# Expert token rows loaded in quarters of 32 partitions and turned by VectorE in 32x32 blocks

## The chip, the cores and the metric

One core of a Trainium2 chip runs the whole program. The metric is the device time of one execution in microseconds (us); less is better.

## The reference

A cross-attention block is followed by four transformer layers (attention, then a mixture of experts) on 16 sequences of 112 tokens, width 256, all in float32. The part that matters here is the mixture of experts, cut down:

```python
def moe(x, wr, wg, wu, wd):            # E = 8 experts, K = 2 of them for each token, FF = 512
    probs = softmax(x @ wr)
    topv, topi = top_k(probs, 2)
    comb = weights_of(topv / sum(topv), topi)
    out = 0
    for e in range(8):
        h = silu(x @ wg[e]) * (x @ wu[e])
        out += comb[..., e:e + 1] * (h @ wd[e])
    return out
# each layer: x = clip(x + attention(rms(x)));  x = clip(x + moe(rms(x)))
```

## The kernel before, in words

The expert stage of a layer works on tokens sorted by expert. GpSimd scatters each token row (256 values, then four more columns with factors of that row) to its two places in `sorted_x`, a tensor in device memory. There are 35 tiles of 128 rows in a layer (`NT = 35`, `SLOT = 128`), each of one expert; 140 in the four layers. A tile T uses the buffers of its parity u.

For one tile:

- SP loads 128 rows of 1040 bytes into `xe[u]`, one row in each partition (`load_tile`, L405). It waits first until the factors of tile T-2 have been copied (`m_r`), since they leave the same buffer.
- TensorE turns the 128x256 tile with two transposes into PSUM (`turn_tile`, L853). ScalarE copies them to `xeT[u]` with the norm's weight as a factor (`copy_tile`, L1218).
- VectorE copies the two factor columns out of `xe[u]` into `er` (`copy_factors`, L1741).
- TensorE multiplies `xeT` with the gate and the up weights (`up`, L859, 2 products of 512 columns each). Each float32 product shows as two matmuls in the trace.
- ScalarE takes a tanh of the gate with a row factor (L1228), and VectorE makes the hidden tile with two instructions (`hidden`, L1747 and L1749). Its end is the semaphore `m_h`.
- TensorE turns the hidden tile with four transposes (`turn_hidden`, L868), ScalarE copies it (L1234), and TensorE multiplies it with the down weights (`down`, L878).
- VectorE copies the result from PSUM to `ye[u]` (`copy_result`, L1756, semaphore `m_y`), and SP stores it (`store_tile`, L409).

The order on each engine is written out by hand, one tile behind another:

- TensorE, tile T: gate product of T, `turn_hidden(T-1)`, up product of T, `turn_tile(T+1)`, `down(T-1)`. `down(T-1)` waits for `copy_result(T-2)`.
- VectorE, tile T: `hidden(T)`, `copy_factors(T+1)`, `copy_result(T-1)`. In the last nine tiles of a layer that isn't the last, work of the next layer follows (rotations, rows of the residual).
- ScalarE, tile T: tanh of T, copy of the hidden of T-1, `copy_tile(T+1)`.
- SP, for T = 2i + u: `load_tile(T+2)`, `store_tile(T-1)`. In the first four tiles a piece of the next layer's weights (L358) or of a residual (L422) stands between them.

Tiles 0 to 5 are written out, so that their rows are constants. Later ones stand in loops of two tiles with a register (on SP the loop of loads 8 to 33), so that SP computes the address of each DMA, and the wait values, in registers. The first two tiles are loaded and turned while the attention of the last sequences still runs.

A TensorE transpose reads `xe` as `(m k) -> k m`: with k of 2, feature 2m + k comes to partition m of half k. The semaphores count on through all layers.

Of the kernel before, what the change touches and what calls it, by code (L numbers as in the profile page):

```python
# [111 lines left out]
def xattn_ffn(nc, x, ctx_1024, w_sim, b_sim, W_qv, b_qv, ln1_w, ln2_w, wq, wk, wv, wo, wr, wg, wu, wd, const, out):  # L112
    with ExitStack() as stack:
# [62 lines left out]
        xe = [sb(f"xe{u}", [128, DX])[:, :] for u in range(2)]  # L176
# [81 lines left out]
        ld_xe = [sem(f"ld_xe{i}") for i in range(2)]  # L258
        st_ye = [sem(f"st_ye{i}") for i in range(2)]
# [20 lines left out]
        m_tx, m_g, m_u, m_th, m_dn, moe_done = (sem(n) for n in ("m_tx", "m_g", "m_u", "m_th", "m_dn", "moe_done"))  # L280
# [32 lines left out]
        def _(sp):  # L313
# [76 lines left out]
            def layer_io(l, last):  # L390

                sp.wait_ge(st_res, 16)
                sp.wait_ge(moe_done, l + 1)
                expert_weights(l)
                if not last:

                    sp.wait_ge(p_sc, l * 32 + 4 * (NP - 2) + 4)
                    raw_weights(l + 1)

                def load_tile(T, u, peeled=False):  # L400
                    if not peeled:
# [24 lines left out]
                sp.wait_ge(scattered[0], (l + 1) * 16 * PARTS[0][1] * TOPK)  # L426
                load_tile(0, 0, True)
                load_tile(1, 1, True)
                if not last:

                    sp.wait_ge(p_v, l * NP + NP)
                    value_weights(l + 1)

                def pair(i, first=False, pieces=False):
                    for u in range(2):
                        load_tile(i * 2 + u + 2, u)
                        if pieces:
                            between(i * 2 + u)
                        if not (first and u == 0):
                            store_tile(i * 2 + u - 1, 1 - u)  # L440

                pair(0, first=True, pieces=True)
                pair(1, pieces=True)
                for i in range(2, WHOLE // 2 - 1):
                    pair(i)

                sp.wait_ge(scattered[1], (l + 1) * 16 * (B - PARTS[0][1]) * TOPK)
                alone(sp)
                with sp.Fori(WHOLE // 2 - 1, NT // 2 - 1) as i:
                    pair(i)  # L450
                load_tile(NT - 1, 0)
                for T in range(NT - 4, NT):
                    store_tile(T, T % 2)
                    if last and T == NT - 3:
# [198 lines left out]
        def _(pe):  # L653
# [129 lines left out]
            def layer(l, last_layer):  # L783
# [64 lines left out]
                def turn_tile(T, u, n, bank=5):  # L848
                    pe.wait_ge(ld_xe[u], l * 16 * TILES[u] + n * 16)
                    if not (isinstance(T, int) and T < 2):  # L850
                        pe.wait_ge(m_xT, l * NT + T)
                    for k in range(KD):
                        last = pe.transpose(ps[:, bank, k * SLOT:k * SLOT + SLOT],  # L853
                                            xe[u][:, 0:D].rearrange("p (m k) -> p k m", k=KD)[:, k], ident)
                    last.then_inc(m_tx, 1)

# [52 lines left out]
                def iteration(b):  # L909
                    g, odd = b // 2, b % 2  # L910
                    more = g + 1 < NP
                    if b:
# [5 lines left out]
                        if b == B - 1:  # L918
                            pe.wait_ge(m_xT, l * NT + 1)
# [8 lines left out]
                        if b == B - 1:  # L928
                            pe.wait_ge(m_xT, l * NT + 2)
# [14 lines left out]
                    else:  # L944
# [3 lines left out]
                        elif more:  # L948
                            heads_of(l, g + 1, 2, 0)
                        else:  # L950
                            up(0, 0, e0, wg_s, 0, m_g)
# [20 lines left out]
                    else:  # L972
                        pe.wait_ge(a_exp, l * 32 + 2 * b + 2)
                        if odd:
                            up(1, 1, e1, wg_s, 2, m_g)
                        else:
                            for T in range(2):
                                turn_tile(T, T, 1, 1 + T)
# [13 lines left out]
                def tile(T, u, n, first=False, early=False, end=False, count=False):  # L992
# [16 lines left out]
                    if not end:  # L1009
                        turn_tile(T + 1, 1 - u, n)  # L1010
# [83 lines left out]
        def _(act):  # L1094
# [89 lines left out]
            def layer(l, last_layer):  # L1184
# [37 lines left out]
                def tanh(T, u):  # L1222
                    act.wait_ge(m_g, l * NT + T + 1)
                    act.wait_ge(m_r, l * NT + T + 1)
# [11 lines left out]
                def iteration(b):  # L1236
# [25 lines left out]
                    if b == B - 2:  # L1262
                        copy_tile(0, 0, 1)
                        copy_tile(1, 1, 2)
                    if b == B - 1:
                        tanh(0, 0)
# [30 lines left out]
                def tile(T, u, first=False, ahead=False, end=False):  # L1297
                    tanh(T, u)
# [7 lines left out]
                    if not end:  # L1306
                        copy_tile(T + 1, 1 - u)
# [8 lines left out]
                tile(1, 1, first=True)  # L1316
                tile(2, 0)
                tile(3, 1)
                gate_exponents(1)
                with act.Fori(2, AHEAD // 2) as i:  # L1320
                    tile(i * 2, 0)
                    tile(i * 2 + 1, 1)

                for T in range(AHEAD, NT):
                    tile(T, T % 2, ahead=not last_layer, end=(T == NT - 1))
# [62 lines left out]
        def _(dve):  # L1388
# [133 lines left out]
            def layer(l, last_layer):  # L1522
# [156 lines left out]

                def gates(h):  # L1680
# [8 lines left out]
                for b in range(B):  # L1689
# [36 lines left out]
                    if b:  # L1726
                        top_two(b - 1)
                    if l == 0 and b == 0:
# [61 lines left out]
                copy_factors(0, 0)  # L1790
                hidden(0, 0)
                copy_factors(1, 1)
# [119 lines left out]
```

## Time and profile before

| | |
|---|---|
| runs shown | 2009.73, 2013.04, 2022.99 us (median 2013.04) |
| profiled execution | 2012.12 us |
| its span, first to last instruction | 2010.3 us |
| TensorE busy | 1913.8 us, 95% of the span |
| VectorE busy | 1183.2 us, 59% |
| ScalarE busy | 1008.4 us, 50% |
| GpSimd busy | 538.1 us, 27% |
| granted TensorE clock, mean | 0.982 of full speed |
| DMA | 88760 packets, 149.39 MB |

How to read it: busy time is a union of an engine's instructions, without registers, branches, semaphores and the issuing of DMAs. Matmuls are pipelined, so a busy TensorE may still have room. The time of an execution lies a little above its span. In a timeline a DMA of SP stands with the time that SP took to issue it, not with its transfer.

### The profile page before, as it was taken

To read this page: it belongs to the slowest core of one execution; us is meant where nothing else is said; L and a number is where in the kernel's file an instruction comes from. 1 tells how busy PE (TensorE), PEld (TensorE's weight loads), DVE (VectorE), ACT (ScalarE), POOL (GpSimd) and SP (SyncE) were. 2 spreads that over 40 slices of the span, in tenths; PEclk is the share of its full clock that TensorE was granted. 3 is DMA by queue.
4 is the path that set the end of the run, shared out by engine and by line. 5 is a ranking of instruction groups with operands and counts; after the bars stand their busy time and mean duration, and the time that the engine had idled before them with its cause. 6 is when DMAs were issued, how large, how long until landed. Compare 5 with 4: busy or idle time off the path is not lost.

```text
span 2010.3 us, 36294 instructions
## 1 busy us (share of the span) xinstructions
PE 1913.8 (95%) x11088; PEld 1417.5 (71%) x11089; DVE 1183.2 (59%) x2901; ACT 1008.4 (50%) x3741; POOL 538.1 (27%) x704
## 2 busy tenths in 40 slices
PE   7999999989999999989999999989999999989994
PEld 5887888656677887656667888656667888756662
DVE  4676778533357888543357878643356878643345
ACT  4547776522336776623336777623235776723231
POOL 3652123230022333340022332440022323420023
PEclk9999999989999999999999999989999999999997
DMA  6323311121112330221121330221121330131123
GB/s 165 114 66 112 115 64 53 54 75 42 57 53 85 116 106 15 75 84 45 53 59 64 133 112 7 78 83 48 42 71 57 115 138 6 48 99 45 42 73 101
DMA packets 88760, 149.39 MB, mean 74 GB/s; under 512 B 13346, under 2 KB 64244, under 8 KB 88500
## 3 DMA queue, kind: packets, MB, share of 16 engines
q1 hardware_dynamic: 74664, 112.85, 17.9%
q0 software_dynamic: 13568, 34.27, 5.7%
q8 instruction: 82, 1.34, 0.3%
q14 instruction: 66, 0.54, 0.1%
q10 hardware_dynamic: 380, 0.38, 0.1%
HBM read 105.87 MB, written 41.59 MB: 73 GB/s over the span
## 4 chain that ended last, share of the span: by engine, by line
PE 73%; DVE 9%; ACT 8%; issue 4%; POOL 3%; another core or an unknown queue 2%; DMA 1%; SPq 0%; POOLq 0%; DVEq 0%; ACTq 0%
PE ps L859 24%; PE ps L878 12%; PE ps L749 7%; ACT parena L1179 7%; PE ps L829 6%; PE ps L805 3%; PE ps L779 3%; PE ps L868 3%; PE ps L794 3%; POOL qk L547 2%; PE ps L757 2%; PE ps L731 2%; DVE rmax L1519 2%; DVE rope L1499 2%
## 5 line engine op out<-in xcount | busy, mean ns | idle before, releaser
L859 PE MATMUL ps<-arena,xeT 128*128 x1120 | 534.8, 600 | 6.9 <-ACT xeT L1218 6.9
L1179 ACT ACTIVATE parena<-ps,nmax 112x112 f32<-112x112 f32 x1024 | 344.7, 386 | 107.1 <-DVE nmax L1520 107.1
L859 PEld LDWEIGHTS ps<-arena,xeT 128*128 128x128 f32 x1120 | 205.5, 194 | 152.3 <-issue 145.2
L547 POOL TENSOR_TENSOR qk<-qk,rope 128x448 f32<-128x448 f32 x128 | 146.4, 1144 | 561.9 <-DVE rope L1503 559.0
L878 PE MATMUL ps<-arena,tarena 128*128 x1120 | 273.0, 388 | 21.4 <-issue 20.2
L1228 ACT ACTIVATE parena<-ps,er 128x512 f32<-128x512 f32 x140 | 96.2, 687 | 389.4 <-PE ps L859 358.5
L749 PE MATMUL ps<-xnT,wqk_s 128*128 128x224 f32 x1280 | 274.0, 357 | 0.0
L526 POOL DMA_INDIRECT y_in<-sorted_y,pos x114 | 111.5, 978 | 584.5 <-DMA sorted_y<-tarena 442.7
L1179 ACT ACTIVATION_READ_ACCUMULATOR parena<-ps,nmax 112x1 f32 x1024 | 245.6, 240 | 0.0
L878 PEld LDWEIGHTS ps<-arena,tarena 128*128 128x128 f32 x1120 | 208.2, 195 | 46.8 <-issue 23.2
L829 PE MATMUL ps<-wo_s,oT 128*112 128x256 f32 x1024 | 237.9, 385 | 1.3 <-issue 1.3
L749 PEld LDWEIGHTS ps<-xnT,wqk_s 128*128 128x128 f32 x1280 | 233.1, 191 | 3.7 <-ACT parena L1179 1.4
L1747 DVE SCALAR_TENSOR_TENSOR parena<-parena,ps 128x512 f32<-128x512 f32 x140 | 96.0, 686 | 199.1 <-ACT parena L1228 182.3
L829 PEld LDWEIGHTS ps<-wo_s,oT 128*112 128x112 f32 x1024 | 175.8, 177 | 42.9 <-issue 2.0
L1218 ACT ACTIVATE xeT<-ps,ln2T 128x128 f32<-128x128 f32 x280 | 87.2, 364 | 184.6 <-PE ps L853 153.8
L1519 DVE TENSOR_REDUCE rmax<-ps 112x8 f32<-112x896 f32 x128 | 138.9, 1085 | 56.6 <-PE ps L779 56.3
L577 POOL DMA_INDIRECT sorted_x<-x_sb,pos_x x128 | 129.8, 1014 | 108.1 <-DVE pos_x L1678 72.7
L1756 DVE COPY tarena<-ps 128x256 f32<-128x256 f32 x140 | 59.3, 424 | 158.6 <-PE ps L878 155.3
L1188 ACT ACTIVATE tarena<-ps 112x448 f32<-112x448 f32 x256 | 130.5, 580 | 41.6 <-PE ps L794 34.3
L1529 DVE TENSOR_TENSOR parena<-parena,rrec 112x896 f32<-112x896 f32 x128 | 139.7, 1092 | 4.4
L1192 ACT ACTIVATE oT<-ps 128x448 f32<-128x448 f32 x128 | 69.4, 544 | 131.5 <-PE ps L805 131.1
L794 PE MATMUL ps<-cst,parena 112*112 112x112 f32 x1024 | 120.8, 260 | 8.7 <-DVE parena L1529 4.8
(185 smaller groups left out, 2729.8 us busy)
## 6 DMA issues: line engine op xcount, KB each, us to landing
xe<-sorted_x SPq DMA_DIRECT2D x140, 130.0 KB
sorted_y<-tarena SPq DMA_DIRECT2D x140, 128.0 KB
arena<-in_L_ffn_wg_dram SPq DMA_DIRECT2D x32, 512.0 KB, 3.7
arena<-in_L_ffn_wu_dram SPq DMA_DIRECT2D x32, 512.0 KB, 4.6
arena<-in_L_ffn_wd_dram SPq DMA_DIRECT2D x32, 512.0 KB, 5.5
arena<-in_ctx_dram SPq DMA_DIRECT2D x15, 375.0 KB
sorted_x<-tarena POOLq DMA_DIRECT2D x8, 568.8 KB, 4.5
qk<-in_L_ffn_wq_dram SPq DMA_DIRECT2D x4, 1024.0 KB
```

The source lines that it names most:

```text
L526: pool.indirect_dma_start(out=y_in[:, b % 2, k, :], out_offset=None, in_=sorted_y[0:FIRST * SLOT, :] if b < PARTS[0][1] else sorted_y, in_ ...
L547: pool.tensor_tensor(q, q, rope[m % 2][:, :], ALU.add).then_inc(g_rope, 1)
L577: pool.indirect_dma_start(out=sorted_x if h == 0 else sorted_x[0:HROWS - WHOLE * SLOT, :], out_offset=bass.IndirectOffsetOnAxis(ap=pos_x[: ...
L749: last = pe.matmul(ps[:, bank, x * TN:x * TN + TN], wqk_s[:, k, n, :], xnT[:, g % 2, k, :], start=(k == 0), stop=(k == KD - 1))
L794: last = pe.transpose(ps[0:S, 4 + j, i * S:i * S + S], prob[:, p * 8 + j * 4 + i, :], ident[0:S, 0:S])
L829: last = pe.matmul(ps[0:S, 6, 0:D], oT[:, p, i * S:i * S + S], wo_s[:, 4 * p + i, :], start=(p == 0 and i == 0), stop=(p == 1 and i == 3))
L859: last = pe.matmul(ps[:, bank, :], xeT[u][:, k, :], w[:, bass.ds(e * 1024 + k * 512, 512)], start=(k == 0), stop=(k == KD - 1))
L878: last = pe.matmul(ps[:, 6, u * D:u * D + D], hidT[:, c, :], wd_s[:, bass.ds(e * 1024 + c * D, D)], start=(c == 0), stop=(c == 3))
L1179: last = act.activation(prob[:, n, :], ps[0:S, bank, h * S:h * S + S], ACT.Exp, bias=nmax[:, b % 2, n:n + 1], scale=SCALE, accum_out=rsum[ ...
L1188: act.activation(probT[:, unit, :], ps[0:S, 4 + unit % 2, 0:GN], ACT.Copy).then_inc(a_pt, 1)
L1519: step(dve.tensor_reduce(rmax[:, hs].rearrange("p (n h) -> p n h", n=2), heads(b, p), AX_X, ALU.max))
L1529: dve.tensor_tensor(prob[:, hs, :], prob[:, hs, :], bc(rrec[:, hs], 2, [S, 8, S]), ALU.mult).then_inc(d_norm, 1)
```

## The change

- `xe[u]` is 256 columns wide. A tile is loaded by four DMAs (quarters), one for each set of 32 partitions. Quarter c takes columns 64c to 64c+63 of all 128 rows: row 32r + j goes to partition 32c + j, at columns 64r to 64r+63. So each partition gets four runs of 256 bytes.
- VectorE turns the whole tile by one transpose instruction in blocks of 32x32, from `xe[u]` to `xeT[u]`, feature 2m + k again on partition m of half k. `m_r` now counts these turns. `turn_tile(T+2)` stands behind `hidden(T)` and ahead of `copy_result(T-1)`; it waits for the four quarters and for the up product of T, the last reader of `xeT[u]`.
- ScalarE multiplies `xeT[u]` with the norm's weight in place.
- The two factor columns of each row are loaded straight into `er` by a fifth DMA (8 bytes in each partition), queued on SP behind `store_tile(T-1)`. It waits for `hidden(T)`, the last reader of `er[:, u]`. The tanh waits for this load.
- TensorE's transposes, `copy_factors` and the semaphore `m_tx` are gone. The first two tiles are turned by VectorE during sequence 14 of the attention.

```diff
-        xe = [sb(f"xe{u}", [128, DX])[:, :] for u in range(2)]
+        xe = [sb(f"xe{u}", [128, D])[:, :] for u in range(2)]
...
                         sp.wait_ge(m_r, l * NT + T - 1)
                         alone(sp)
-                    sp.dma_start(xe[u], sorted_x[bass.ds((NT - 1) * SLOT - T * SLOT, SLOT), :]).then_inc(ld_xe[u], 16)
+                    for c in range(4):
+                        src = sorted_x[bass.ds((NT - 1) * SLOT - T * SLOT, SLOT), 64 * c:64 * c + 64]
+                        sp.dma_start(xe[u][32 * c:32 * c + 32, :].rearrange("j (r x) -> j r x", r=4),
+                                     src.rearrange("(r j) x -> j r x", r=4)).then_inc(ld_xe[u], 16)
+
+                def load_factors(T, u, peeled=False):
+                    if not peeled:
+
+                        sp.wait_ge(m_h, l * NT + T - 1)
+                        alone(sp)
+                    sp.dma_start(er[:, u, :], sorted_x[bass.ds((NT - 1) * SLOT - T * SLOT, SLOT), D + 1:D + 3]).then_inc(ld_er[u], 16)
...
-                load_tile(0, 0, True)
-                load_tile(1, 1, True)
+                for u in range(2):
+                    load_tile(u, u, True)
+                for u in range(2):
+                    load_factors(u, u, True)
...
                         if not (first and u == 0):
                             store_tile(i * 2 + u - 1, 1 - u)
+                        load_factors(i * 2 + u + 2, u)
...
-                    if not end:
-                        turn_tile(T + 1, 1 - u, n)
...
-                def copy_tile(T, u, bank=5):
-                    act.wait_ge(m_tx, l * NT + T + 1)
+                def scale_tile(T, u):
+                    act.wait_ge(m_r, l * NT + T + 1)
                     alone(act)
                     for k in range(KD):
-                        last = act.activation(xeT[u][:, k, :], ps[:, bank, k * SLOT:k * SLOT + SLOT], ACT.Copy,
-                                              scale=ln2T[:, bass.ds(l, 1), k])
+                        last = act.activation(xeT[u][:, k, :], xeT[u][:, k, :], ACT.Copy, scale=ln2T[:, bass.ds(l, 1), k])
...
+                def turn_tile(T, u, n):
+
+                    dve.wait_ge(ld_xe[u], l * 64 * TILES[u] + n * 64)
+                    if not (isinstance(T, int) and T < 2):
+                        dve.wait_ge(m_u, l * NT + T - 1)
+                    alone(dve)
+                    dve.transpose(xeT[u][:, :, :].rearrange("p k (r j) -> p k r j", r=4),
+                                  xe[u].rearrange("p (r i k) -> p k r i", r=4, k=KD)).then_inc(m_r, 1)
...
-                def copy_factors(T, u):
-
-                    dve.wait_ge(m_tx, l * NT + T + 1)
-                    dve.tensor_copy(er[:, u, :], xe[u][:, D + 1:D + 3]).then_inc(m_r, 1)
...
                     hidden(T, u)
-                    copy_factors(T + 1, 1 - u)
+                    if not (isinstance(T, int) and T + 2 >= NT):
+                        turn_tile(T + 2, u, n - u + 2)
```

## Rows read from the trace of the kernel before

**Rows 1.** The page: busy time of the engines; share of the chain by engine.

```profile
PE 1913.8 (95%) x11088; PEld 1417.5 (71%) x11089; DVE 1183.2 (59%) x2901; ACT 1008.4 (50%) x3741; POOL 538.1 (27%) x704
...
PE 73%; DVE 9%; ACT 8%; issue 4%; POOL 3%; another core or an unknown queue 2%; DMA 1%; SPq 0%; POOLq 0%; DVEq 0%; ACTq 0%
```

**Rows 2.** Chain of waits, 440 to 452 us: start, length (us), engine, line, count.

```profile
440.39 0.22 PE ps L853 x2
440.61 1.73 PE ps L878 x8
442.34 1.72 PE ps L859 x4
444.06 0.47 PE ps L868 x4
444.52 1.72 PE ps L859 x4
```

**Rows 3.** Windows: length, busy us of PE, PEld, DVE, ACT, POOL; granted clock.

```profile
440.00:480.00 40.00, 40.00 (x153) 25.74 (x152) 12.90 (x28) 12.16 (x28) 0.00 (x0) 1.00 0.15 43
...
415.00:432.00 17.00, 9.68 (x25) 5.85 (x24) 5.08 (x13) 1.91 (x4) 12.79 (x33) 0.70 0.28 86
155.00:160.00 5.00, 3.44 (x26) 3.12 (x27) 3.38 (x6) 2.80 (x8) 1.75 (x2) 1.00 0.63 236
```

**Rows 4.** Timeline of SP from tile 6's store: start, issue time (us), line.

```profile
443.07 0.35 SPq L409 DMA_DIRECT2D sorted_y<-tarena  x1
444.24 0.35 SPq L405 DMA_DIRECT2D xe<-sorted_x  x1
448.93 0.35 SPq L409 DMA_DIRECT2D sorted_y<-tarena  x1
449.69 0.34 SPq L405 DMA_DIRECT2D xe<-sorted_x  x1
```

**Rows 5.** Timeline of SP where rows are constants; loads of several runs per partition.

```profile
803.49 0.60 SPq L350 DMA_DIRECT2D qk<-in_L_ffn_wq_dram  x1
...
858.39 0.36 SPq L405 DMA_DIRECT2D xe<-sorted_x  x1
858.79 0.60 SPq L358 DMA_DIRECT2D wo_s<-in_L_ffn_wo_dram  x1
```

**Rows 6.** Timeline of VectorE in one tile: start, length, idle time before.

```profile
446.36 0.75 DVE L1749 SCALAR_TENSOR_TENSOR parena<-parena,er,ps 128x512 f32<-128x512 f32 x1 [0.86 <-PE ps L859]
447.03 0.16 DVE L1741 COPY er<-xe 128x2 f32<-128x2 f32 x1
448.33 0.42 DVE L1756 COPY tarena<-ps 128x256 f32<-128x256 f32 x1 [1.14 <-PE ps L878]
```

**Rows 7.** DMA strip from 449.6 to 451.6 us, 40 slices: GB/s, packets, queue share.

```profile
GB/s 0 0 0 102 225 307 328 369 348 369 287 184 103 0 0 0 0 0 0 0 21 104 83 62 146 104 270 270 395 354 271 312 167 84 21 0 0 0 0 0
DMA packets 288, 0.26 MB, mean 132 GB/s; under 512 B 32, under 2 KB 288, under 8 KB 288
...
q1 hardware_dynamic: 288, 0.26, 44.5%
```

**Rows 8.** Groups by form, VectorE: busy us, mean ns of one, idle before.

```profile
L1499 DVE STREAM_SHUFFLE rope<-ps 128x448 f32<-128x448 f32 x160 | 106.2, 664 | 1.3 <-issue 0.7
...
L1756 DVE COPY tarena<-ps 128x256 f32<-128x256 f32 x140 | 59.3, 424 | 158.6 <-PE ps L878 155.3 <-issue 2.2 <-DVE oh_b L1558 0.9
...
L1535 DVE TENSOR_SCALAR x_sb<-x_sb 112x256 f32<-112x256 f32 x64 | 18.8, 294 | 2.2
```

**Rows 9.** Timeline of SP: stores of tiles 29 and 30, first layer.

```profile
581.26 0.35 SPq L409 DMA_DIRECT2D sorted_y<-tarena  x1
...
588.63 0.35 SPq L409 DMA_DIRECT2D sorted_y<-tarena  x1
```

**Rows 10.** Timeline, SP and VectorE, where the first layer's expert stage begins.

```profile
367.04 0.80 SPq L405 DMA_DIRECT2D xe<-sorted_x  x2
...
373.29 1.09 DVE L1519 TENSOR_REDUCE rmax<-ps 112x8 f32<-112x896 f32 x1 [2.56 <-PE ps L779]
```

More of the change, by code:

```diff
@@ L258, in xattn_ffn @@
         ld_xe = [sem(f"ld_xe{i}") for i in range(2)]
+        ld_er = [sem(f"ld_er{i}") for i in range(2)]
         st_ye = [sem(f"st_ye{i}") for i in range(2)]
@@ L278, in xattn_ffn @@
             "d_rope", "d_max", "d_norm", "d_wo", "d_lg", "d_x", "d_yr", "d_oh", "d_rt", "d_pos", "d_te", "d_out", "d_gate"))
-        m_tx, m_g, m_u, m_th, m_dn, moe_done = (sem(n) for n in ("m_tx", "m_g", "m_u", "m_th", "m_dn", "moe_done"))
+        m_g, m_u, m_th, m_dn, moe_done = (sem(n) for n in ("m_g", "m_u", "m_th", "m_dn", "moe_done"))
         m_xT, m_tanh, m_hT = (sem(n) for n in ("m_xT", "m_tanh", "m_hT"))
@@ L453, in layer_io @@
                     store_tile(T, T % 2)
+                    if T == NT - 4:
+                        load_factors(NT - 1, 0)
                     if last and T == NT - 3:
@@ L846, in layer @@
                 wr_l = wr_s[:, bass.ds(l, 1), :, :].rearrange("p a k e -> p (a k) e")
[L848 to L855, printed above, removed]
                 def up(T, u, e, w, bank, done):
@@ L917, in iteration @@
                             pe.wait_ge(d_rope, l * 40 + g * LOADS + LOADS - 1)
-                        if b == B - 1:
-                            pe.wait_ge(m_xT, l * NT + 1)
                         scores(l, b, 0)
@@ L927, in iteration @@
                             pe.wait_ge(d_rt, l * 2 + 1)
-                        if b == B - 1:
-                            pe.wait_ge(m_xT, l * NT + 2)
                         scores(l, b, 1)
@@ L950, in iteration @@
                         else:
+                            pe.wait_ge(m_xT, l * NT + 1)
                             up(0, 0, e0, wg_s, 0, m_g)
@@ L974, in iteration @@
                         if odd:
+                            pe.wait_ge(m_xT, l * NT + 2)
                             up(1, 1, e1, wg_s, 2, m_g)
-                        else:
-                            for T in range(2):
-                                turn_tile(T, T, 1, 1 + T)
                     if b == RANK_STEP:
@@ L1262, in iteration @@
                     if b == B - 2:
-                        copy_tile(0, 0, 1)
-                        copy_tile(1, 1, 2)
+                        scale_tile(0, 0)
+                        scale_tile(1, 1)
                     if b == B - 1:
-                        tanh(0, 0)
+                        tanh(0, 0, 1)
                     if b:
@@ L1295, in early, with tile @@
                             copy_in(n, 1, 1, 5, 256)
-                def tile(T, u, first=False, ahead=False, end=False):
-                    tanh(T, u)
+                def tile(T, u, n, first=False, ahead=False, end=False):
+                    tanh(T, u, n)
                     if first:
@@ L1306, in tile @@
                     if not end:
-                        copy_tile(T + 1, 1 - u)
+                        scale_tile(T + 1, 1 - u)
                     if ahead:
@@ L1315, in layer @@
                 copy_hidden(0)
-                tile(1, 1, first=True)
-                tile(2, 0)
-                tile(3, 1)
+                tile(1, 1, 1, first=True)
+                tile(2, 0, 2)
+                tile(3, 1, 2)
                 gate_exponents(1)
                 with act.Fori(2, AHEAD // 2) as i:
-                    tile(i * 2, 0)
-                    tile(i * 2 + 1, 1)
+                    tile(i * 2, 0, i + 1)
+                    tile(i * 2 + 1, 1, i + 1)
                 for T in range(AHEAD, NT):
-                    tile(T, T % 2, ahead=not last_layer, end=(T == NT - 1))
+                    tile(T, T % 2, T // 2 + 1, ahead=not last_layer, end=(T == NT - 1))
                 if not last_layer:
@@ L1727, in layer @@
                         top_two(b - 1)
+                    if b == B - 2:
+                        turn_tile(0, 0, 1)
+                        turn_tile(1, 1, 1)
                     if l == 0 and b == 0:
@@ L1788, in pair @@
                     tile(i * 2 + 1, 1, i + 1)
-                copy_factors(0, 0)
                 hidden(0, 0)
-                copy_factors(1, 1)
+                turn_tile(2, 0, 2)
                 add_attention(B - 1)
```

4 lines of the change are left out of this document (2 added, 2 removed).

## The prediction, made before the changed kernel was run

> **What bounds the kernel now.** I read the page's first and fourth part, then the chain of waits and the windows of a stretch in the expert stage, then the timelines of SP and VectorE there, last the DMA strip. TensorE is busy 95% of the span and carries 73% of the chain [rows 1]; no other engine comes near. In the expert stage the chain is TensorE alone: one tile is two transposes (L853, 0.22 us), the down product (1.73), the gate product (1.72), four transposes of the hidden (0.47) and the up product (1.72), together 5.86 us [rows 2], and in 40 us TensorE is never idle at a granted clock of 1.00 [rows 3]. SP and VectorE follow this beat: a store every 5.86 us [rows 4]. In each layer the 21 stores of tiles 7 to 27 come at that distance, in the last layer those of 28 to 33 too; in the other layers tiles 28 to 33 carry work of the next layer and take about 7.4 us [rows 9]. SP spends most of a tile waiting at the store, for the result's copy on VectorE; that wait is slack today.
>
> **What goes.** L853's pair, 0.22 to 0.23 us of the chain per tile [rows 2]. If TensorE stayed the bound, a tile would take 5.63 us.
>
> **What is added, and where.** VectorE gets one transpose of 128x256 per tile in place of a copy of the factors; SP gets four DMAs more per tile (four quarters and the factors in place of one load). ScalarE reads SBUF where it read PSUM, in an engine that is idle half of the tile: nothing. These stand in a new order, and the order is the point:
> - VectorE: hidden(T), turn(T+2), copy_result(T-1), hidden(T+1), turn(T+3), copy_result(T).
> - SP: store(T-1), factors(T+2), the four quarters of load(T+3), store(T).
>
> store(T-1) waits for copy_result(T-1); the quarters of T+3 are queued behind it; turn(T+3) waits for them on VectorE; copy_result(T) stands behind turn(T+3), and store(T) waits for that. So there is a closed loop with one tile in it: the tile can't be shorter than the sum round it, whatever TensorE needs. Before, the load was queued behind the same store, but who waited for it was L853 on TensorE, well after it had landed, and no VectorE instruction stood behind it. hidden(T) needs nothing of this loop and TensorE runs on until down(T+1), which waits for copy_result(T): the stall then shows there.
>
> **The loop's sum**, from the end of one copy_result to the end of the next:
> 1. Store: the copy ends at 448.75 (448.33 + 0.42) [rows 6], the store starts at 448.93 and takes 0.35 [rows 4]: 0.53.
> 2. Factors: in this loop a DMA with a computed row starts 0.41 after the one ahead of it (449.28 to 449.69) and takes 0.34 [rows 4]: 0.75. Their wait, for hidden(T), is over by then.
> 3. The loop's branch, now every second tile between store and load (443.42 to 444.24, 0.82 in place of 0.41) [rows 4], then between factors and load: 0.20 on average.
> 4. Quarters. Preparation: 0.41 for the first, about 0.35 for each other, which computes its row again but has no semaphore to wait for; where rows are fixed, the gap is 0.04 (858.75 to 858.79) [rows 5]. Issue: one run per partition takes 0.34 [rows 4]. A load of several runs per partition takes 0.60 (four runs of 1 KB on 64 partitions; also 0.60 for two runs after a long idle time) [rows 5]. A quarter has four runs on 32 partitions, so I take the 0.60; the other end is 0.34. Sum: 1.01 + 3 x 0.95 = 3.86.
> 5. Landing. A load issued at 449.69 moves its last bytes near 451.35: the strip from 449.6 has slices of 0.05 us, and the second hump ends in the 35th [rows 7]. That is 1.32 after the issue's end, 0.75 of it bytes moving. The last quarter has a fourth of the bytes: 0.76 to 1.32, I take 1.0.
> 6. The turn. No row shows this operation. Below it lies a plain VectorE instruction on 112x256 in SBUF (294 ns), above it the shuffle across partitions of 128x448 (664 ns); the copy of 128x256 takes 424 [rows 8]. I take 0.42, by its equal number of elements. Releases and gaps: 0.1.
> 7. copy_result: 0.42.
>
> 0.53 + 0.75 + 0.20 + 3.86 + 1.0 + 0.42 + 0.1 + 0.42 = **7.28 us**. This is more than 5.63, and more than the 5.86 of today. The ends: with issue 0.34, fixed-row gaps for three quarters (say 0.12 each), landing 0.76 and a turn of 0.29 it is 5.2, under TensorE's need; with landing 1.32, turn 0.66 and 0.1 more for a register of the new wait it is 7.9.
>
> **The total.** Loads with computed rows go to tiles 8 to 33, so the loop holds copies 6 to 30. 21 steps in each of 4 layers and 3 more in the last (28 to 30) stand at 5.86 today: 87 x (7.28 - 5.86) = +124 us. In the other layers' tiles of 7.4 us [rows 9] the loop just fits. Those, and the last tiles, gain 0.23 on some 25 places: -6. At the start of the stage the two loads of 0.80 us together [rows 10] become eight quarters and two small ones. With fixed rows the eight take some 8 x 0.64 = 5.1 from 367.04 on, the last landing near 373.2; the turn of tile 1 then ends near 373.6, where VectorE's maximum started at 373.29 [rows 10]. That maximum is on the chain: with the four transposes gone from TensorE there (0.46), +2 over four layers. The first five tiles have fixed rows and the weights' pieces on SP: their loop is 5 to 6 us, about what they take. Sum: 2012.1 of the profiled execution + 124 - 6 + 2 = **2132 us**. That execution lies 1 us under the median of the runs (2013.0), so the two are one base.
>
> **A rule that speaks against the change.** The strip shows 288 packets (32 of them under 512 B, the completions) taking 44.5% of 16 engines for 2 us [rows 7]: 49 ns for one; the loads' runs were 1040 B and become 256 B, which no row isolates. The Trainium skill, page "DMA: Bandwidth & Descriptors", section "Specifications", asks for at least 512 B, since below this the engine "does read-modify-write". By it this would be the small-run rival below, near 2180 in place of 2132.
>
> **Rivals.**
> - *SP keeps up* (ends faster). Place: the same loop. If the quarters issue in 0.34 each and don't compute their row again, the loop falls under 5.63 and TensorE stays the bound. The point that decides: from the end of copy_result to the last quarter's issue end at most about 3.7 us (I sum 5.34). Gain: 0.23 x some 112 tiles = 26: 1986 us. For it: SP waits most of a tile today, and most one-run issues are 0.34. Against: the four-run rows, and a preparation of 0.41 that each DMA here shows. Chance 0.10.
> - *Cheap issue, full preparation.* Quarters at 0.34, all else as summed: the loop is 6.24, 87 x 0.38 = +33, less 4: 2041 us. For it: the equal transfers of one run. Against: the same rows of 0.60. Chance 0.17.
> - *The clock falls.* The loop leaves TensorE idle 1.65 us in one place of each tile. A stretch with 1.56 us idle of 5 kept a granted clock of 1.00; one with 7.3 us idle of 17 had 0.70, so some 10 us at 1.2 GHz in place of 2.4 [rows 3]. If every second tile ran at the lower level, it would take 11.3, the mean with 5.63 is 8.5: 87 x 1.2 more, 2236 us. For it: the gap comes in every tile. Against: the equal gap that cost nothing. Chance 0.06.
> - *Small runs are slow.* If a run of 256 B takes as long as two of today's packets, 0.1 us, a quarter's eight per engine take 0.79 in place of the 0.19 that I scaled. The quarters come 0.95 apart, so only the last shows: landing 1.55, loop 7.83, 87 x 0.55 = +48: 2180 us. Against: nothing but the absence of a row. Chance 0.07.
>
> **How the numbers follow.** The loop as summed: 0.60, 2132, with its own bounds (6.4 to 7.9) 2055 to 2190. About 1% is what a measurement of this kernel tells from no change, so 1993 to 2033. Faster: the first rival, 0.10. Within 1%: loops of 5.7 to 6.1, something over half of the cheap-issue case: 0.10. Slower: the rest, 0.80. The range leaves out most of the first rival and of the clock case: 2005 to 2210.
>
> **What would show it.** Right: L853 gone and TensorE's share of the span below 90%; in the middle of a layer stores 7.0 to 7.6 us apart; SP with hardly a wait at the store; VectorE's turn idle some 4 to 5 us before, ended by the DMA of xe; TensorE idle before L878, ended by VectorE's L1756 (its number shifted); 0.9 to 1.0 us from quarter to quarter. Wrong in size: quarters of 0.34 or 0.05 apart. Wrong in the step: stores at 5.63 with SP still waiting, and the turn never idle for xe.

## The result, and the profile after

The changed kernel takes 2041.28 us (median of 10 runs, 2031.43 to 2051.05) against 2016.94 for the kernel before on the same chip (10 runs): a ratio of 1.0129, 95% interval 1.0099 to 1.0159. The forecast was 2132. The direction came, and about a fifth of the size: the profiled execution is 2036.52 us where that of before was 2012.12, so +24.4 us instead of +120.

The page of the changed kernel, as [rows 1]: busy time by engine, the chain by engine, then two groups of instructions (busy us and mean ns of one, idle time before it and what ended that).

```profile
PE 1903.1 (94%) x10808; PEld 1371.6 (67%) x10809; DVE 1206.5 (59%) x2901; ACT 1013.8 (50%) x3741; POOL 536.7 (26%) x704
...
PE 45%; SPq 13%; issue 11%; DVE 11%; DMA 10%; ACT 5%; POOL 2%; another core or an unknown queue 2%; DVEq 1%; POOLq 0%; ACTq 0%
...
L885 PE MATMUL ps<-arena,tarena 128*128 x1120 | 280.2, 394 | 46.9 <-issue 22.9
...
L1685 DVE STREAM_TRANSPOSE xeT<-xe 128x256 f32<-128x256 f32 x140 | 62.3, 445 | 407.0 <-DMA xe<-sorted_x 402.9
```

TensorE's share of busy time hardly moved, but its share of the chain fell from 73% to 45%. What grew in its place are the members of the loop: SP's queue, issue, VectorE and the DMA. The turns together wait 403 us for the DMA of `xe`. A share of busy time alone would have hidden all of this.

In the loop of tiles, SP's timeline of the changed kernel, as [rows 4] (start, issue time; x4 is the four quarters together, from the first issue's start to the last one's end):

```profile
475.68 0.38 SPq L420 DMA_DIRECT2D sorted_y<-tarena  x1
476.31 0.35 SPq L416 DMA_DIRECT2D er<-sorted_x  x1
477.06 1.85 SPq L408 DMA_DIRECT2D xe<-sorted_x  x4
481.43 0.37 SPq L420 DMA_DIRECT2D sorted_y<-tarena  x1
482.05 0.35 SPq L416 DMA_DIRECT2D er<-sorted_x  x1
483.14 0.84 SPq L408 DMA_DIRECT2D xe<-sorted_x  x2
```

VectorE there, as [rows 6] (in brackets the idle time before it):

```profile
475.11 0.39 DVE L1763 COPY tarena<-ps 128x256 f32<-128x256 f32 x1
...
480.49 0.45 DVE L1685 STREAM_TRANSPOSE xeT<-xe 128x256 f32<-128x256 f32 x1 [3.62 <-DMA xe<-sorted_x]
480.88 0.37 DVE L1763 COPY tarena<-ps 128x256 f32<-128x256 f32 x1
```

And TensorE's down product in that tile:

```profile
475.76 1.99 PE L885 MATMUL ps<-arena,tarena 128*128 x8 [0.26 <-DVE tarena L1763]
```

The loop can be read off row by row, from the end of one `copy_result` (475.50) to the end of the next (481.25): release 0.18, store 0.38, gap 0.25, factors 0.35, gap 0.40, quarters 1.85, from the last quarter's issue end (478.91) to the turn's start 1.58, turn to copy 0.39, copy 0.37. Sum 5.75. Where the loop's branch lies between factors and quarters (482.40 to 483.14) the gap is 0.74 in place of 0.40, so the mean is about 5.92. That is hardly above the 5.86 of [rows 2]: TensorE needs less than before, but in the middle of the first layer about every second down product comes some 0.2 us late, as here.

The chain of waits of the changed kernel shows what a further quarter costs (start, length, what):

```profile
477.06 0.33 SPq L408
477.39 0.05 issue
...
477.57 0.33 SPq L408
```

An issue is 0.33 and the preparation 0.18: 0.51 from quarter to quarter, not 0.95. Nor is it mainly the preparation that spaces them. Where the rows are constants, as for tile 2, SP computes nothing and the gaps are 0.04, but each quarter behind the first then takes 0.43 to issue, and the four take nearly as long:

```profile
372.62 1.77 SPq L408 DMA_DIRECT2D xe<-sorted_x  x4
```

Counted from the ends of `copy_result` of both traces, the 24.4 us come from these stretches (four layers together): up to tile 0 +4.2, tiles 0 to 6 +2.3, tiles 6 to 22 +13.9 (a step of 5.94 in the first layer and of 6.10 to 6.16 in the others), tiles 22 to 27 +16.0 (steps of 6.43 to 6.76), tiles 27 to 30 -6.7, tiles 30 to 34 -4.7, the end -0.6. The others' longer step in the middle is on SP: in the second layer factors and quarters lie 0.47 or, with the branch, 0.95 apart, in the first 0.40 or 0.74. In tiles 22 to 27 GpSimd gathers rows (L542). SP, then GpSimd, of the changed kernel in one such tile:

```profile
559.83 0.38 SPq L420 DMA_DIRECT2D sorted_y<-tarena  x1
560.45 0.35 SPq L416 DMA_DIRECT2D er<-sorted_x  x1
561.20 2.78 SPq L408 DMA_DIRECT2D xe<-sorted_x  x4
```

```profile
561.38 0.92 POOL L542 DMA_INDIRECT y_in<-sorted_y,pos  x1 [13.23 <-DVE x_sb L1472]
```

The four quarters took 2.78 in place of 1.85 while the gather was being issued. In the last layer no quarters of these tiles were stretched so, but one landing was: behind two gathers, issued at 1963.87 and 1965.11, the turn came 3.7 us after the last quarter's issue end (1966.12), and that step took 8.47:

```profile
1969.85 0.45 DVE L1685 STREAM_TRANSPOSE xeT<-xe 128x256 f32<-128x256 f32 x1 [4.63 <-DMA xe<-sorted_x]
```

That is not all of the 16.0: in each layer one of these tiles also lost 0.3 to 0.9 us on SP between its store and its quarters, for which the trace shows no cause.

### The profile page after: what moved, and what is told of

It is laid out like the page before. It is cut to its first block, busy times and chain, and to the rows that moved or that the text cites. A ratio compares the mean times of both kernels' runs of the same rounds, so it can differ in the third digit from the quotient of the medians.

```text
span 2034.7 us, 37264 instructions
## 1 busy us (share of the span) xinstructions
PE 1903.1 (94%) x10808; PEld 1371.6 (67%) x10809; DVE 1206.5 (59%) x2901; ACT 1013.8 (50%) x3741; POOL 536.7 (26%) x704
## 4 chain that ended last, share of the span: by engine, by line
PE 45%; SPq 13%; issue 11%; DVE 11%; DMA 10%; ACT 5%; POOL 2%; another core or an unknown queue 2%; DVEq 1%; POOLq 0%; ACTq 0%
DMA xe<-sorted_x 9%; PE ps L765 9%; PE ps L845 8%; SPq L408 7%; PE ps L866 5%; ACT parena L1179 4%; PE ps L821 4%; PE ps L810 4%; PE ps L795 4%; PE ps L885 2%; DVE tarena L1763 2%; SPq L420 2%; PE ps L773 2%; SPq L416 2%
## 5 line engine op out<-in xcount | busy, mean ns | idle before, releaser
L885 PE MATMUL ps<-arena,tarena 128*128 x1120 | 280.2, 394 | 46.9 <-issue 22.9
L1685 DVE STREAM_TRANSPOSE xeT<-xe 128x256 f32<-128x256 f32 x140 | 62.3, 445 | 407.0 <-DMA xe<-sorted_x 402.9
L542 POOL DMA_INDIRECT y_in<-sorted_y,pos x114 | 111.5, 978 | 604.0 <-DMA sorted_y<-tarena 452.3
L1218 ACT ACTIVATE xeT<-xeT,ln2T 128x128 f32<-128x128 f32 x280 | 96.8, 395 | 59.9 <-DVE xeT L1685 57.7
L810 PEld LDWEIGHTS ps<-cst,parena 112*112 112x112 f32 x1024 | 106.1, 133 | 26.7 <-issue 10.0
```

The source lines that it names most:

```text
L810: last = pe.transpose(ps[0:S, 4 + j, i * S:i * S + S], prob[:, p * 8 + j * 4 + i, :], ident[0:S, 0:S])
L885: last = pe.matmul(ps[:, 6, u * D:u * D + D], hidT[:, c, :], wd_s[:, bass.ds(e * 1024 + c * D, D)], start=(c == 0), stop=(c == 3))
```

## The experiments

The theory after this result: the loop through SP and VectorE sets the tile, with its DMA issues as the price. The rivals: VectorE's turn costs by itself; short runs land slowly; or the splitting of the load costs apart from any loop. A time is compared only with runs of the kernel before from the same chip. The first four runs shared a chip (before: 2019.0 us), the next four another (before: 2032.45), then two shared one (before: 2016.55), and the last two had one run each on another (before: 2033.09, one run).

**The load queued ahead of the store.** In the SP pair, with one more load ahead of the stage:

```diff
+                load_tile(2, 0)
...
-                        load_tile(i * 2 + u + 2, u)
+                        if not (held and u == 1):
+                            load_tile(i * 2 + u + 3, 1 - u)
...
                             store_tile(i * 2 + u - 1, 1 - u)
```

> The changed kernel, but SP issues the quarters of a tile ahead of the store that stood ahead of them (load of T+3 before store of T-1). Loop theory: from copy_result to copy_result by way of SP there are now two tiles in place of one, so the sum round the loop (about 5.95 us) is spread over two and no longer counts. TensorE sets the tile: 5.63 us in place of 5.95 to 6.15, some 0.98 to 0.99 of the kernel before (1980 to 2000 us), and VectorE's turn waits for its DMA hardly at all. Rival (the count): 512 runs of 256 bytes, 128 of 8 bytes and four more DMAs slow the tile wherever they are queued; then the tile stays near 6.0 us and the time near 2040.

1978.53 us, ratio 0.9788 (0.9743 to 0.9833); a tile takes 5.63 in all four layers. VectorE and SP:

```profile
474.57 0.44 DVE L1686 STREAM_TRANSPOSE xeT<-xe 128x256 f32<-128x256 f32 x1
475.64 0.42 DVE L1764 COPY tarena<-ps 128x256 f32<-128x256 f32 x1 [0.63 <-PE ps L886]
```

```profile
472.25 1.85 SPq L408 DMA_DIRECT2D xe<-sorted_x  x4
476.24 0.37 SPq L420 DMA_DIRECT2D sorted_y<-tarena  x1
476.87 0.35 SPq L416 DMA_DIRECT2D er<-sorted_x  x1
```

The quarters now go out some 4 us ahead of the store behind which they stood. The turn has no idle time before it, and the copy waits for TensorE again. Every DMA and every VectorE instruction of the change is still there: what cost time is their order. The gathers are there too, and one stretches a load as before (it is issued at 556.57):

```profile
556.75 2.62 SPq L408 DMA_DIRECT2D xe<-sorted_x  x4
```

Yet tiles 22 to 27 take 5.61 to 5.62 in all layers, so out of the loop the overlap costs nothing. This version is faster than both kernels.

**The turn queued behind the copy.** The same loop cut on the other engine:

```diff
                     hidden(T, u)
-                    if not (isinstance(T, int) and T + 2 >= NT):
-                        turn_tile(T + 2, u, n - u + 2)
...
                     copy_result(T - 1, 1 - u, n)
+                    if not (isinstance(T, int) and T + 2 >= NT):
+                        turn_tile(T + 2, u, n - u + 2)
```

> The changed kernel, but VectorE turns tile T+2 behind copy_result(T-1), not ahead of it; SP is as in the change. Loop theory: copy_result, and so the store, no longer stands behind the turn that waits for the load; the way from copy_result(T-1) by SP, the quarters, the turn of T+3, hidden(T+2) to copy_result(T+1) is about 7.5 us, but for two tiles. Tile 5.63 us, time within 0.5% of the run with the sooner load. Rival (the count of DMAs and runs): near 2040, as nothing of the transfers changes.

1992.83 us, 0.9855 (0.978 to 0.993), the tile again 5.63:

```profile
476.08 0.42 DVE L1763 COPY tarena<-ps 128x256 f32<-128x256 f32 x1 [0.99 <-PE ps L885]
476.42 0.43 DVE L1685 STREAM_TRANSPOSE xeT<-xe 128x256 f32<-128x256 f32 x1
```

Two cuts at different places free the same time, so it was a loop, and not the price of one member. The time is 0.7% above that of the sooner load, where at most 0.5% was expected, but the intervals of the two overlap. In the profiled executions this one falls back by 8.1 and 7.5 us in the second and third layer before their tile 0. There, around the last attention steps, its granted clock was 0.66 (825 to 835 us) and 0.50 (1287 to 1297), and in the sooner load it stayed at 1.00. Why it fell in this run alone is not shown.

**Eight DMAs per load.** Each quarter in two halves of 16 partitions:

```diff
-                        sp.dma_start(xe[u][32 * c:32 * c + 32, :].rearrange("j (r x) -> j r x", r=4),
-                                     src.rearrange("(r j) x -> j r x", r=4)).then_inc(ld_xe[u], 16)
+                        src = src.rearrange("(r j) x -> j r x", r=4)
+                        for h in range(2):
+                            j0 = 32 * c + 16 * h
+                            sp.dma_start(xe[u][j0:j0 + 16, :].rearrange("j (r x) -> j r x", r=4),
+                                         src[16 * h:16 * h + 16]).then_inc(ld_xe[u], 16)
```

> The changed kernel with each quarter issued as two DMAs of 16 partitions: the same bytes and the same runs, four more DMAs in a tile. Loop theory: each added DMA puts its 0.50 us (0.32 issue and 0.18 preparation, as the quarters show) into the loop, so the tile goes from about 6.05 to 8.0 us wherever the loop holds; with 24 tiles or more of each layer, 175 to 230 us more than the change, about 2220 to 2270. Rival (the runs, not the issues, are what costs): bytes and runs are the same, so the time stays within 1% of the change's 2041.

2267.18 us, 1.1233 (1.1189 to 1.1277); a tile takes 7.88 to 8.05, the mean of tiles 6 to 22 in each layer. SP, VectorE, TensorE, and a window of 100 us (busy us of PE, PEld, DVE, ACT, POOL; granted clock):

```profile
507.03 3.85 SPq L411 DMA_DIRECT2D xe<-sorted_x  x8
```

```profile
504.54 0.45 DVE L1688 STREAM_TRANSPOSE xeT<-xe 128x256 f32<-128x256 f32 x1 [6.00 <-DMA xe<-sorted_x]
```

```profile
505.56 2.64 PE L888 MATMUL ps<-arena,tarena 128*128 x8 [2.24 <-DVE tarena L1766]
508.00 2.96 PE L869 MATMUL ps<-arena,xeT 128*128 x4
```

```profile
460.00:560.00 100.00, 81.69 (x249) 46.88 (x248) 25.15 (x48) 23.33 (x50) 0.00 (x0) 0.91 0.16 33
```

Four more issues add 3.85 - 1.85 = 2.0 us to the loop, and the tile grows by 1.8 to 1.9, with the stall where the prediction put it, at the down product. In addition the granted clock falls to 0.91: after an idle 2.24 us the down product took 2.64 in place of 1.99 and the next product 2.96. The changed kernel itself kept its clock:

```profile
440.00:560.00 120.00, 117.21 (x403) 68.25 (x401) 42.23 (x81) 37.67 (x82) 3.77 (x4) 1.00 0.22 48
```

**The kernel before, with its load in four DMAs** of 32 whole rows:

```diff
-                    sp.dma_start(xe[u], sorted_x[bass.ds((NT - 1) * SLOT - T * SLOT, SLOT), :]).then_inc(ld_xe[u], 16)
+                    for c in range(4):
+                        src = sorted_x[bass.ds((NT - 1) * SLOT - T * SLOT, SLOT), :]
+                        sp.dma_start(xe[u][32 * c:32 * c + 32, :], src[32 * c:32 * c + 32, :]).then_inc(ld_xe[u], 16)
```

> The kernel before with its load of a tile cut into four DMAs of 32 partitions, whole rows of 1040 bytes: SP issues three more DMAs per tile, and TensorE turns as before. Loop theory: SP's time is hidden, since no engine's copy stands behind the load in a loop of one tile: the kernel before within 0.5%, tile 5.86 us. Rival (the issues cost by themselves): 105 more DMAs in a layer at 0.5 us would be 1% to 10% more.

2034.99 us, 1.0087 (1.0065 to 1.011), which misses the expectation, though the tile in the middle stays at 5.86. All of it arises at the stage's start. SP, TensorE and VectorE there, as [rows 10]:

```profile
367.07 3.86 SPq L407 DMA_DIRECT2D xe<-sorted_x  x8
```

```profile
372.33 0.51 PE L855 MATMUL ps<-cst,xe 128*128 128x128 f32 x2 [1.65 <-DMA xe<-sorted_x]
372.76 2.86 PE L807 MATMUL ps<-tarena,v_s 112*64 112x448 f32 x8
```

```profile
377.37 1.09 DVE L1521 TENSOR_REDUCE rmax<-ps 112x8 f32<-112x896 f32 x1 [6.68 <-PE ps L781]
```

The two first tiles now need eight issues, and TensorE waits for them in the midst of the attention, so VectorE's maximum starts 4.1 us later than in [rows 10]. Part of that is the clock: from 372.5 to 375 us 0.64 was granted, and the product behind the wait took 2.86, in the kernel before 1.72. In the changed kernel it is VectorE that waits for these loads (1.08 us), and the maximum starts at 373.31.

**The kernel before, four DMAs only for tiles 2 to 34**, the first two in one as they were:

```diff
-                    sp.dma_start(xe[u], sorted_x[bass.ds((NT - 1) * SLOT - T * SLOT, SLOT), :]).then_inc(ld_xe[u], 16)
+                    src = sorted_x[bass.ds((NT - 1) * SLOT - T * SLOT, SLOT), :]
+                    for c in range(1 if peeled else 4):
+                        rows_c = slice(0, SLOT) if peeled else slice(32 * c, 32 * c + 32)
+                        sp.dma_start(xe[u][rows_c, :], src[rows_c, :]).then_inc(ld_xe[u], 16)
```

> The kernel before with four DMAs of 32 partitions for tiles 2 to 34 of a layer, and one DMA for the two tiles that are loaded during the attention. The run with four DMAs everywhere took 0.87% more, and its profile has all of it in one place, where TensorE waits for tile 1 at the stage's start. If that is the place, this run is within 0.4% of the kernel before; if the added issues cost by themselves, it keeps most of the 0.87%.

2032.62 us, 0.9993 (0.997 to 1.0016). So 33 of 35 loads in four DMAs cost nothing where no loop goes through them; the 0.9% was the start alone.

**Whole runs.** The changed kernel with quarters of 32 whole rows (1 KB per partition in place of four times 256 bytes):

```diff
-                        src = sorted_x[bass.ds((NT - 1) * SLOT - T * SLOT, SLOT), 64 * c:64 * c + 64]
-                        sp.dma_start(xe[u][32 * c:32 * c + 32, :].rearrange("j (r x) -> j r x", r=4),
-                                     src.rearrange("(r j) x -> j r x", r=4)).then_inc(ld_xe[u], 16)
+                        src = sorted_x[bass.ds((NT - 1) * SLOT - T * SLOT, SLOT), 0:D]
+                        sp.dma_start(xe[u][32 * c:32 * c + 32, :], src[32 * c:32 * c + 32, :]).then_inc(ld_xe[u], 16)
```

> The changed kernel with each quarter loaded as 32 whole rows of 1 KB (columns 0 to 255) in place of 128 runs of 256 bytes: same bytes, same number of DMAs, a fourth of the runs. The turn then gives the experts rows in a wrong arrangement, so the layers compute with other values; the work is the same. Loop theory: a quarter's issue and preparation stay at 0.50 us, so only the landing (1.58 us from the end of the last issue to the turn) can change the loop. If short runs are what makes it 1.58, it falls toward the 1.0 to 1.3 of a whole load, the tile to about 5.65 to 5.75 and the time to 2010 to 2025; if they are not, the time stays within 0.5% of the change, ratio 1.008 to 1.018.

2048.54 us, 1.0081 (1.0055 to 1.0107). SP and VectorE:

```profile
473.65 1.85 SPq L408 DMA_DIRECT2D xe<-sorted_x  x4
```

```profile
476.96 0.45 DVE L1684 STREAM_TRANSPOSE xeT<-xe 128x256 f32<-128x256 f32 x1 [3.50 <-DMA xe<-sorted_x]
```

The issue is the same 1.85. From its end (475.50) to the turn it is 1.46 in place of 1.58, and the tiles of 6 to 22 are 0.06 to 0.13 shorter: runs a quarter as long cost about 0.1 us of a tile. The Trainium skill, page "DMA: Bandwidth & Descriptors", section "Specifications", asks for 512 B or more. In this kernel the difference is that 0.1. The strip of the changed kernel from 478.5 to 480.5 us has 432 packets, all under 512 B:

```profile
q1 hardware_dynamic: 432, 0.10, 31.3%
```

That is 23 ns for one, where [rows 7] gave 49 for about four times the bytes. So a byte does take longer in short runs, but a short packet is not as dear as a long one.

**The factors behind the quarters.** On SP the factors of the tile ahead stand behind its quarters, no longer between store and quarters:

```diff
                         if not (first and u == 0):
+                            load_factors(i * 2 + u + 1, 1 - u)
                             store_tile(i * 2 + u - 1, 1 - u)
-                        load_factors(i * 2 + u + 2, u)
...
```

> The changed kernel with the factors of a tile queued on SP behind the quarters, so that a store is followed by the quarters at once. No DMA is added or taken away. Loop theory: the 0.60 us of the factors (0.35 issue, 0.25 preparation) leave the loop, which falls from 5.75 and 6.15 to about 5.15 and 5.55, under TensorE's 5.63: tile 5.63, ratio to the kernel before 0.98 to 0.99. Rival (number of DMAs and runs): nothing changes, ratio 1.01.

2010.62 us, 0.9893 (0.9856 to 0.993); mean steps of 5.52 to 5.63 in tiles 6 to 22, but of 5.80 to 6.13 in tiles 22 to 27.

```profile
478.70 0.45 DVE L1686 STREAM_TRANSPOSE xeT<-xe 128x256 f32<-128x256 f32 x1 [1.43 <-DMA xe<-sorted_x]
479.07 0.39 DVE L1764 COPY tarena<-ps 128x256 f32<-128x256 f32 x1
```

One DMA of 8 bytes per partition out of the loop brings it under TensorE's need in the middle of a layer, where the turn still waits, but in time that nobody needs. The loop is only shorter, not cut: where the gathers fall it still sets the tile, and the gain is half of the sooner load's.

**Eighths, with the load ahead of the store:** the edits of the first and the third together.

> The run with eighths (2267 us) with the load issued ahead of the store, as in the run with the sooner load: ten DMAs per tile, the same as with eighths. Loop theory: the loop spans two tiles again, so what is left is SP's own time in a tile, about 0.4 + 0.6 + 0.4 + 3.85 + 0.2 to 0.4 for preparation and branch, 5.5 to 5.9 us: close to TensorE's 5.63. Time 1980 to 2030, at least 230 us less than with eighths. Rival (number of DMAs): stays above 2200.

2046.92 us, 1.0071 (1.0046 to 1.0096), above the expected stretch.

```profile
470.28 3.88 SPq L411 DMA_DIRECT2D xe<-sorted_x  x8
474.49 0.37 SPq L423 DMA_DIRECT2D sorted_y<-tarena  x1
475.37 0.35 SPq L419 DMA_DIRECT2D er<-sorted_x  x1
476.14 3.85 SPq L411 DMA_DIRECT2D xe<-sorted_x  x8
```

The same ten DMAs per tile cost 12% in the loop and under 1% out of it. What is left is SP itself: its instructions stand one behind the other, and its own period (470.28 to 476.14, 5.86) now is the bound. Tiles 6 to 22 take 5.84 to 6.02, and tiles 22 to 27 take 6.34 to 6.59, where the gathers fall.

**What sets the issue time.** Four kernels load a tile with other shapes. For the first, one DMA of 128 partitions with four runs each:

```diff
-                    for c in range(4):
...
+                    src = sorted_x[bass.ds((NT - 1) * SLOT - T * SLOT, SLOT), :]
+                    sp.dma_start(xe[u].rearrange("j (r x) -> j r x", r=4),
+                                 src.rearrange("j (r x) -> j r x", r=4)[:, :, 0:64]).then_inc(ld_xe[u], 16)
```

> Each tile is loaded by one DMA: partition p takes from row p four runs of 256 bytes that begin 260 bytes apart, so the DMA has 512 runs, four times a quarter's, and the tile stands in another arrangement than the reference needs (and takes some of the factor columns). It asks what sets the issue time that I mis-sized. Theory A (issue goes by the number of runs above some 128): a quarter (32 x 4 runs) and a load of before (128 x 1) both have 128 runs and issue in 0.33 to 0.35, the weight loads of 0.60 have 256; then this DMA issues in about 1.1 us. Rival B (one DMA costs one issue of 0.33 to 0.35 whatever its runs, and the 0.60 belongs to the weights' tensors): 0.33 to 0.36. In both the loop falls under 5.63 us and TensorE sets the tile: some 1.5 to 2% under the kernel before (0.980 to 0.987). If runs of 256 bytes were slow to land, 512 of them would show it: the turn would start over 2.5 us after the issue's end; I expect 1.6 to 2.0.

The second has r=2 and runs of 128 columns:

> As the one with 512 runs, but two runs of 512 bytes per partition that begin 520 bytes apart: 256 runs in one DMA for the tile, in another arrangement than the reference needs. Theory A (issue by the number of runs): 0.60 us, as the weight loads with 256 runs. Rival B (one issue price whatever the runs): 0.33 to 0.36. TensorE sets the tile in both, 5.63 us, and the time lies within 0.5% of the one with 512 runs; issue's end to the turn 1.4 to 1.8 us.

1978.53 us (0.9814, 0.9777 to 0.985) and 1980.17 us (0.9803, 0.9763 to 0.9842). SP in either:

```profile
451.73 0.57 SPq L407 DMA_DIRECT2D xe<-sorted_x  x1
```

```profile
454.83 0.57 SPq L407 DMA_DIRECT2D xe<-sorted_x  x1
```

Both 0.57: neither theory fits both. The price doesn't go up with the number of runs, but it is well above a quarter's 0.33. The turn starts 2.2 and 2.1 us after the issue's end, later than I expected of either.

The third and the fourth have two DMAs of 64 partitions, with two and with four runs each:

> Each tile is loaded by two DMAs of 64 partitions with two runs of 512 bytes per partition (they begin 520 bytes apart, so the tile stands in another arrangement than the reference needs, with some factor columns). A DMA has 128 runs, as a quarter has, but on 64 partitions, as the weight load of 0.60 has. The DMAs with 256 and 512 runs on 128 partitions both issued in 0.57 us, so the price has steps. Theory C (what counts is whether a DMA has more than 128 runs): 0.33 to 0.36 each, the pair with its gap about 0.85 us. Rival D (what counts is several runs per partition on more than 32 partitions): 0.57 to 0.60 each, the pair about 1.33. The loop is then about 4.6 or 5.1 us, both under 5.63: some 0.98 of the kernel before in both.

> As the one with two DMAs of 128 runs, but four runs of 256 bytes per partition (they begin 260 bytes apart, another arrangement than the reference needs): 256 runs on 64 partitions, the very shape of the weight load of 0.60. Theory C and rival D both say 0.57 to 0.60 each, the pair with its gap about 1.33 us; if it is 0.35 each, the price belongs to the weights' tensors or to the 128 partitions. Some 0.98 of the kernel before.

2017.53 and 2015.84 us beside 2033.09, one run each. SP in the third and in the fourth:

```profile
453.57 1.30 SPq L408 DMA_DIRECT2D xe<-sorted_x  x2
```

```profile
456.50 1.30 SPq L408 DMA_DIRECT2D xe<-sorted_x  x2
```

1.30 less a gap of 0.18 is 0.56 for each, with 128 runs as with 256. So it isn't the count of runs: in this load several runs per partition cost 0.56 to 0.57 on 64 and on 128 partitions, and 0.32 to 0.33 on 32 or 16. Between these shapes rival D holds, but it is no general rule. The changed kernel's load of the context has three runs of 1 KB on each of 125 partitions. The first few, one behind another, took over 1 us to issue, but the four from 51 to 77 us took 0.26:

```profile
58.52 0.26 SPq L325 DMA_DIRECT2D arena<-in_ctx_dram  x1
```

Both times are 0.992 of that one run, above the expected 0.98: the turn starts 1.8 to 1.9 us after the last issue's end, and tiles 6 to 22 take 5.61 to 5.77, so the loop is about as long as TensorE's tile, not 4.6 or 5.1.

## Why the prediction was right in direction and off in size

1. *What bounds, and what goes:* held. Without the transposes TensorE's tile is 5.63, as both cuts of the loop show.
2. *The closed loop:* held. Either cut of it brings the tile to 5.63, four more issues in it lengthen the tile by nearly what they take, and the stall stands at the down product. Of the prediction's signs, the turn idle for `xe` came (3.62), and the stores 7.0 to 7.6 us apart and TensorE under 90% did not (5.75 to 6.15, and 94%).
3. *Step 4 of the loop's sum, the quarters, failed.* It put 3.86, measured are 0.40 + 1.85 = 2.25. Two things were mis-sized. The issue of 0.60 came from rows of several runs per partition [rows 5], all on 64 partitions or more; on 32 partitions it is 0.33, and the four shape runs show that in this load it was not the tensor or the count of runs. The preparation of a further quarter is 0.18, not 0.35. That is 4 x 0.27 + 3 x 0.17 = 1.6 us of the loop. The sum also took issue and preparation as two prices that add: with constant rows the preparation goes, and a quarter behind another costs 0.43 + 0.04 all the same, against 0.33 + 0.18.
4. *Steps 5 and 6, landing and turn, were too short.* The strip of the changed kernel from 478.5 to 480.5 us (40 slices of 0.05 us, as [rows 7]) shows bytes up to the 31st slice:

```profile
GB/s 20 102 87 118 113 46 31 62 31 21 56 36 67 87 77 118 108 72 31 26 21 31 92 87 154 149 72 26 10 15 5 0 0 0 0 0 0 0 0 0
```

   So the last bytes come at 480.05, 1.14 after the issue's end, near the 1.0 that I took. But the turn starts 0.44 later, at 480.49, and for that step I had 0.1 of releases and gaps. The chain of waits divides the 0.44 into 0.27 until VectorE's queue is released and 0.17 until the turn starts:

```profile
478.59 1.74 DMA xe<-sorted_x
480.32 0.03 issue
...
480.49 0.09 DVE xeT L1685
```

   From the issue's end to the copy's end I summed 1.94; it is 2.34.
5. *The small terms:* the gap ahead of the factors is 0.25, where I took 0.41; the branch is 0.17 on average in the first layer, where I took 0.20. With all measured terms 7.28 becomes about 5.92, and 87 x (5.92 - 5.86) would be +5 us.
6. *The total:* so most of what was measured is not the loop as summed, and that the forecast was not further off is luck. Of the 87 steps that were to bring +124 us the stretches of tiles 6 to 27 bring +29.9 and tiles 27 to 30 of the last layer +1.7. The late tiles of the other layers and the last tiles gave back 13.1 (forecast 6). The start of the stage with its first tiles cost 6.5 (forecast 2), and not by the path that was forecast: in the first layer VectorE's maximum started at 373.31, as before. Half of the +29.9 is tiles 22 to 27, where the gathers fall, and some 9 of it the longer steps on SP in the later layers; no step of the prediction saw either.

The rivals: *cheap issue, full preparation* had named 2041 us, and of its two conditions the first came true. Its second did not, and the landing made up for it, so that its loop of 6.24 is close to the 5.94 to 6.16 measured partly by offsetting errors. *SP keeps up* failed although its point of decision was met: from the copy's end to the last issue's end the loop takes 3.41 (475.50 to 478.91), with the branch 0.34 more, about the 3.7 that it asked for, but the landing is longer than it assumed. *The clock falls* didn't happen at a stall of 0.26 us, and did at 2.24 us in the eighths. *Small runs are slow* is refuted for this kernel by the whole runs: 0.1 us of a tile, not 0.55 (by its own terms 0.60: 1.0 - 0.19 + 0.79 is 1.60, not 1.55), and by the 23 ns of a packet, not 0.1 us.

What stays open: why SP pays more for several runs per partition on 64 partitions than on 32, and less for the context's load on 125; what fills the 0.27 us between the last bytes and the release; and how the quarters and the gathers hinder each other in tiles 22 to 27.

## What to carry to other kernels

When a change adds DMAs, ask first whether a loop goes through their queue: which instruction they stand behind, who waits for them, and whether that engine also holds what the first instruction waits for. If so, each DMA costs nearly its full issue and preparation. Queue the load ahead of the store that waits: here the same DMAs then cost nothing until the queue itself was full. Take the issue price from a DMA of the same number of partitions and runs that stands in the same place, behind a wait or directly behind another DMA, and measure it alone if there is no such row.

## What the runs showed of the hardware

- SP's issue of one DMA from a computed row: 0.33 for four runs on each of 32 partitions, 0.34 to 0.35 for one run on 128 [rows 4], 0.56 to 0.57 for two or four runs on 64 or 128 partitions. From constant rows, 0.04 behind another DMA, the quarter takes 0.43 in place of 0.33.
- From the issue's end of a load to the start of the VectorE instruction that waits for it: 1.46 for the last quarter in whole rows and 1.58 in short runs, 1.8 to 1.9 for the last half of a tile, 2.1 to 2.2 for a whole tile in several runs per partition.
- VectorE's transpose of 128x256 in blocks of 32x32 takes 0.445 us, about the copy of the same size (424 ns in [rows 8]).
- TensorE kept a granted clock of 1.00 over 120 us in which it was busy 117.21, with at most 0.85 us idle before one down product, and was granted 0.91 over 100 us in which it was busy 81.69, with up to 2.28 us idle in one place.
- SP's four quarters took 2.78 and 2.62 in place of 1.85 while GpSimd issued a gather.
